# Expert stage: which earlier stores a slot waits for, and where the padding slots stand

### What does this kernel compute?

```python
logits = xt @ router_w.T + router_b
probs = jax.nn.softmax(logits, axis=-1)
topk_p, topk_i = lax.top_k(probs, TOP_K)          # TOP_K = 2 of 16 experts
...
def expert_step(acc, packed):
    w1e, b1e, w2e, b2e, ge = packed
    h = jax.nn.gelu(xt @ w1e.T + b1e, approximate=False)
    y = h @ w2e.T + b2e
    return (acc + y * ge[:, None], None)
```

### What does the change do?

The order of the slots is made anew. Every seventh position takes a padding slot for as long as any are left, and the others keep their order. For each slot the range of batches that its rows come from is worked out from the counts that each batch left behind (`cnt16` now keeps one row for each batch). A slot waits for a store only if that store belongs to one of the three slots before it, has another expert, and its range of batches meets the slot's own; stores of four or more slots back are always waited for. The table is now signalled in two parts: `table` (where to load, which expert) first, and `landing` (what to wait for), later. VectorE's chain has 34 linked steps in place of 12, and TensorE gets 15 one-column matmuls and three others.

```diff
+GAP = 7
+FAR = 65536.0
...
-                d.tensor_copy(cnt16[:], cnt[:, 0, :]).then_inc(pos_ready, 1)
+                d.tensor_copy(cnt16[:, f + 1, :], cnt[:, 0, :]).then_inc(pos_ready, 1)
...
             pool.wait_ge(rows_seen, B)
-            pool.wait_ge(table, 1)
+            pool.wait_ge(landing, 1)
             for j in range(SLOTS):
                 add_slot(j, j % RING)
...
+            link(d.tensor_scalar(spare[:], psO[:, 32:33], -1.0, float(SLOTS), ALU.mult, ALU.add))
...
+            link(d.tensor_scalar(seq, seventh[:], spare[:], None, ALU.min))
+            last = seq.rearrange("p (k r) -> p k r", r=GAP)[:, :, GAP - 1]
+            link(d.tensor_tensor(seq, iotaj[:], seq, ALU.subtract))
+            link(d.tensor_scalar(extra[:], seventh[:].rearrange("p (k r) -> p k r", r=GAP)[:, :, GAP - 1], spare[:], FAR,
+                                 ALU.is_lt, ALU.mult))
+            link(d.tensor_tensor(last, last, extra[:], ALU.add))
+            link(d.tensor_scalar(ind[0:E, 0, :], seq[0:E, :], tiles_f[0:E, 1:2], None, ALU.is_ge))
...
-            link(d.scalar_tensor_tensor(slot_f[:, 2, :], psS[:, 0:SLOTX], float(E), iotaj[:], ALU.is_equal, ALU.mult))
-            link(d.tensor_tensor(slot_f[:, 2, :], slot_f[:, 2, :], psS[:, SLOTX:2 * SLOTX], ALU.max))
...
+            d.tensor_copy(slot_i[:, 0, :], slot_f[:, 0, :]).then_inc(table, 1)
+            dve.wait_ge(held_sum, 1)
+            for c in range(2):
+                ins = d.scalar_tensor_tensor(cmp2[0:B - 1, c, :], psW[0:B - 1, 0:SLOTX], -float(c * (SLOT - 1)),
+                                             start_of[0:B - 1, :], ALU.add, ALU.is_le)
+            ins.then_inc(cmp_ready, 1)
+            d.memset(span[:, :, 0:RING], 0.0)
+            dve.wait_ge(span_sum, 1)
+            link(d.tensor_copy(span[:, 0:2, RING:], psW[:, 512:512 + 2 * SLOTX].rearrange("p (a j) -> p a j", a=2)))
+            lo, hi, ex = (span[:, c, RING:] for c in range(3))
+            for m in range(1, RING):
+                lo_m, hi_m, ex_m = (span[:, c, RING - m:RING - m + SLOTX] for c in range(3))
+                d.tensor_tensor(meet[:, 0, :], lo, hi_m, ALU.is_le)
+                link(d.tensor_tensor(meet[:, 1, :], lo_m, hi, ALU.is_le))
+                link(d.tensor_tensor(meet[:, 0, :], meet[:, 0, :], meet[:, 1, :], ALU.mult))
+                link(d.tensor_tensor(meet[:, 1, :], ex, ex_m, ALU.not_equal))
+                link(d.tensor_tensor(meet[:, 0, :], meet[:, 0, :], meet[:, 1, :], ALU.mult))
+                link(d.scalar_tensor_tensor(meet[:, 1, :], iotaj[:], 1.0 - m, meet[:, 0, :], ALU.add, ALU.mult))
...
             for k in range(RING):
                 ins = d.tensor_scalar(seen_i[:, k, :], slot_f[:, 2, :], float(RING - 1 - k), 32.0 / RING, ALU.add, ALU.mult)
             link(ins)
-            link(d.tensor_scalar(seen_i[:], seen_i[:], -32, 16, ALU.bitwise_and, ALU.bitwise_or))
+            d.tensor_scalar(seen_i[:], seen_i[:], -32, 16, ALU.bitwise_and, ALU.bitwise_or).then_inc(landing, 1)
             link.end()
-            d.tensor_copy(slot_i[:, 0, :], slot_f[:, 0, :]).then_inc(table, 1)
...
+            for f in range(1, B):
+                ins = t_.matmul(psW[0:E, f:f + 1], cnt16[:, f, :], ones16[:, 0:1], start=True, stop=True)
+            ins.then_inc(counts, 1)
```

More of the change, by code:

```diff
@@ L141, in build @@
         cnt = sb("cnt", [P, 2, E])
-        cnt16 = sb("cnt16", [P, E], BF16)
+        cnt16 = sb("cnt16", [P, B + 1, E], BF16)
         before16 = sb("before16", [P, P], BF16)
@@ L163, in build @@
         tiles_f = sb("tiles_f", [P, 2])
-        ind = sb("ind", [P, 2, SLOTX])
+        spare, extra = sb("spare", [P, 1]), sb("extra", [P, SLOTX // GAP])
         slot_f = sb("slot_f", [P, 3, SLOTX])
         slot_i = sb("slot_i", [P, 2, SLOTX], mybir.dt.int32)
+        seventh = sb("seventh", [P, SLOTX])
         fillrow = sb("fillrow", [P, E], mybir.dt.int32)
@@ L170, in build @@
         first_count = nc.dram_tensor("first_count", [1, RING], F32).ap()
+        held = wide_f[0:E, 0:B]
+        only, start_of = wide_f[0:E, 128:128 + SLOTX], wide_f[:, 256:256 + SLOTX]
+        cmp2 = wide_f[:, 384:384 + 2 * SLOTX].rearrange("p (a j) -> p a j", a=2)
+        span = wide_f[:, 768:768 + 3 * (SLOTX + RING)].rearrange("p (a j) -> p a j", a=3)
+        meet = wide_f[:, 1152:1152 + 3 * SLOTX].rearrange("p (a j) -> p a j", a=3)
+        ind = wide_f[:, 1536:1536 + 2 * SLOTX].rearrange("p (a j) -> p a j", a=2)
+        seq = wide_f[:, 1792:1792 + SLOTX]
         wstage = [wide_f[:, k * 1024:(k + 1) * 1024] for k in range(6)]
@@ L260, in build @@
         ch_tab = sem("ch_tab")
+        only_ready, held_sum, cmp_ready, span_sum, landing = (
+            sem("only_ready"), sem("held_sum"), sem("cmp_ready"), sem("span_sum"), sem("landing"))
         filled = sem("filled")
@@ L436, in _ @@
             g.memset(ones16[:], 1.0).then_inc(consts, 1)
-            g.memset(cnt16[:], 0.0).then_inc(consts, 1)
+            g.memset(cnt16[:, 0, :], 0.0).then_inc(consts, 1)
             link(g.memset(fill[:], 0.0))
@@ L759, in _ @@
             d.tensor_tensor(rows[:, A1LO, :], rows[:, A1LO, :], rows[:, A1HI, :], ALU.subtract).then_inc(setup_done, 1)
-            link = Link(dve, ch_setup, 0, 6)
+            link = Link(dve, ch_setup, 0, 7)
             link(d.tensor_tensor(v_all[:], xbs, xas, ALU.subtract))
@@ L767, in _ @@
             link(d.tensor_copy(spill[:], spilli[:]))
+            link(d.tensor_scalar(iotaji[:], iotaj[:], 1.0 / GAP, -(GAP // 2) / GAP, ALU.mult, ALU.add))
+            d.tensor_copy(seventh[:], iotaji[:])
             link(d.tensor_scalar(invalid[:], valid[:], -1.0, 1.0, ALU.mult, ALU.add))
@@ L1036, in _ @@
             body(B + 2, False, False, False, link)
-            link = Link(dve, ch_tab, 0, 12)
+            link = Link(dve, ch_tab, 0, 34)
             dve.wait_ge(counts, 1)
@@ L1046, in _ @@
             dve.wait_ge(tiles_sum, 1)
-            link(d.tensor_copy(tiles_f[0:E, 1:2], psO[0:E, 16:17]))
-            link(d.tensor_scalar(ind[0:E, 0, :], iotaj[0:E, :], tiles_f[0:E, 1:2], None, ALU.is_ge))
+            link(d.tensor_scalar(spare[:], psO[:, 32:33], -1.0, float(SLOTS), ALU.mult, ALU.add))
+            d.tensor_copy(tiles_f[0:E, 1:2], psO[0:E, 16:17])
+            link(d.tensor_scalar(seq, seventh[:], spare[:], None, ALU.min))
[5 more added lines that the diff above has]
+            link(d.tensor_scalar(ind[0:E, 0, :], seq[0:E, :], tiles_f[0:E, 1:2], None, ALU.is_ge))
             d.tensor_scalar(ind[0:E, 1, :], ind[0:E, 0, :], tiles_f[0:E, 0:1], None, ALU.mult).then_inc(ind_ready, 1)
+            d.tensor_copy(held[:, 1:B], psW[0:E, 1:B])
+            link(d.tensor_tensor(tiles_f[0:E, 1:2], tiles_f[0:E, 1:2], tiles_f[0:E, 0:1], ALU.subtract))
+            d.scalar_tensor_tensor(only, seq[0:E, :], tiles_f[0:E, 1:2], ind[0:E, 0, :], ALU.is_ge, ALU.subtract)\
+                .then_inc(only_ready, 1)
             dve.wait_ge(slot_sum, 1)
-            link(d.scalar_tensor_tensor(slot_f[:, 1, :], psS[:, SLOTX:2 * SLOTX], -1.0, iotaj[:], ALU.mult, ALU.add))
+            link(d.scalar_tensor_tensor(slot_f[:, 1, :], psS[:, SLOTX:2 * SLOTX], -1.0, seq, ALU.mult, ALU.add))
+            d.tensor_scalar(start_of, slot_f[:, 1, :], float(SLOT), None, ALU.mult)
             link(d.tensor_scalar(slot_f[:, 0, :], psS[:, 0:SLOTX], float(REGION / SLOT), None, ALU.mult))
@@ L1054, in _ @@
             d.tensor_scalar(slot_i[:, 1, :], slot_f[:, 1, :], float(SLOT), float(DUMMY), ALU.mult, ALU.min)
-            link(d.scalar_tensor_tensor(slot_f[:, 2, :], psS[:, 0:SLOTX], float(E), iotaj[:], ALU.is_equal, ALU.mult))
-            link(d.tensor_tensor(slot_f[:, 2, :], slot_f[:, 2, :], psS[:, SLOTX:2 * SLOTX], ALU.max))
+            d.tensor_copy(span[:, 2, RING:], psS[:, 0:SLOTX])
             link(d.tensor_scalar(slot_f[:, 0, :], psS[:, 0:SLOTX], float(E - 1), None, ALU.min))
+            d.tensor_copy(slot_i[:, 0, :], slot_f[:, 0, :]).then_inc(table, 1)
[16 more added lines that the diff above has]
+                link(d.scalar_tensor_tensor(meet[:, 1, :], iotaj[:], 1.0 - m, meet[:, 0, :], ALU.add, ALU.mult))
+                if m == 1:
+                    link(d.scalar_tensor_tensor(meet[:, 2, :], iotaj[:], 1.0 - RING, meet[:, 1, :], ALU.add, ALU.max))
+                else:
+                    link(d.tensor_tensor(meet[:, 2, :], meet[:, 2, :], meet[:, 1, :], ALU.max))
+            link(d.tensor_scalar(slot_f[:, 2, :], meet[:, 2, :], 0.0, None, ALU.max))
             for k in range(RING):
@@ L1254, in rank_of @@
                               mask[:, i, :].unsqueeze(1).broadcast_to([P, T - 1 - i, E]), start=False, stop=False)
-                t_.matmul(o, ones16[:], cnt16[:].unsqueeze(1).broadcast_to([P, T, E]), start=False, stop=True)\
+                t_.matmul(o, ones16[:], cnt16[:, f, :].unsqueeze(1).broadcast_to([P, T, E]), start=False, stop=True)\
                     .then_inc(rank_psum, 1)
@@ L1300, in _ @@
```

(11 more changed lines are left out.)

### What did one profiled run look like?

How to read it: one execution, slowest core, us unless ns; L and a number is a source line. 1 busy time by engine, 2 the same in 40 slices (tenths; PEclk the granted TensorE clock), 3 DMA queues, 4 the chain that set the end, 5 groups by cost and what they waited for, 6 DMA issues and landing times. The chain is left out here.

```text
span 1617.4 us, 30949 instructions
## 1 busy us (share of the span) xinstructions
PE 1395.7 (86%) x8791; PEld 1226.3 (76%) x8792; DVE 1160.8 (72%) x3417; ACT 620.7 (38%) x1543; POOL 956.5 (59%) x836
## 2 busy tenths in 40 slices
PE   0599999999999999999998999650998998898980
PEld 0488888888888888888887888540997888888880
DVE  3776778988988988989989986443665665565650
ACT  2123333323323323324323333320675665565650
POOL 2653434764764764764755752325676777777774
PEclk9999999999999999999999999865899999999995
DMA  7631221231222222322323210513344444444442
GB/s 207 190 80 43 74 65 49 83 88 48 86 76 58 88 64 69 89 57 74 91 53 78 81 41 20 160 30 104 54 73 59 66 66 61 62 66 63 66 61 26
DMA packets 115409, 119.99 MB, mean 74 GB/s; under 512 B 15758, under 2 KB 106091, under 8 KB 115179
## 3 DMA queue, kind: packets, MB, share of 16 engines
q1 hardware_dynamic: 74554, 84.50, 19.4%
q0 software_dynamic: 37664, 27.29, 11.9%
q10 hardware_dynamic: 3088, 6.98, 1.3%
HBM read 80.14 MB, written 38.58 MB: 73 GB/s over the span
## 5 line engine op out<-in xcount | busy, mean ns | idle before, releaser
L553 POOL DMA_INDIRECT out<-yr,destu x218 | 347.3, 1593 | 136.9 <-issue 68.8
L1159 PE MATMUL psM<-w4h,a3l 128*128 128x512 f32 x768 | 315.0, 410 | 47.2 <-DVE a3l L807 47.2
L1159 PE MATMUL psM<-w4h,a3h 128*128 128x512 f32 x768 | 301.2, 392 | 0.0
L1159 PE MATMUL psM<-w4l,a3h 128*128 128x512 f32 x768 | 300.0, 391 | 0.0
L493 POOL DMA_INDIRECT sorted_x<-xrow,posu x192 | 215.8, 1124 | 56.9 <-issue 54.4
L479 POOL TENSOR_TENSOR p<-c,vk 128x384 f32<-128x384 f32 x128 | 132.3, 1033 | 173.4 <-DVE pk L789 104.2
L1159 PEld LDWEIGHTS psM<-w4h,a3l 128*128 128x128 f32 x768 | 145.1, 189 | 72.9 <-issue 47.6
L1323 PE MATMUL psM<-xTh,a3l 128*128 128x256 f32 x436 | 135.5, 311 | 43.7 <-DVE xTl L1080 41.9
L824 DVE SCALAR_TENSOR_TENSOR dyp<-psM,v_all,dyp 128x128 f32<-128x128 f32 x576 | 165.3, 343 | 8.3 <-PE psM L1164 7.2
L708 ACT ACTIVATE hTc<-psM,biasc 128x256 f32<-128x256 f32 x436 | 170.2, 478 | 0.0
L1159 PEld LDWEIGHTS psM<-w4h,a3h 128*128 128x128 f32 x768 | 144.5, 188 | 32.4
(11 more groups left out here) (228 smaller groups left out, 3050.8 us busy)
## 6 DMA issues: line engine op xcount, KB each, us to landing
vk<-path_rows SPq DMA_DIRECT2D x64, 384.0 KB, 5.3
xg<-sorted_x SPq DMA_DIRECT2D x112, 132.0 KB
w_all<-w SPq DMA_DIRECT2D x2, 4096.0 KB, 15.9
vj<-path_rows SPq DMA_DIRECT2D x32, 192.0 KB
b1i<-path_rows SPq DMA_DIRECT2D x64, 96.0 KB
g1i<-path_rows SPq DMA_DIRECT2D x64, 96.0 KB
a1i<-path_rows SPq DMA_DIRECT2D x64, 96.0 KB
out<-h SPq DMA_DIRECT2D x16, 320.0 KB
```

Source lines behind the costliest of these rows:

```text
L553: g.indirect_dma_start(out=out, out_offset=bass.IndirectOffsetOnAxis(ap=destu[:, k, s:s + 1], axis=0), in_=yr[:, k, s * D:(s + 1) * D], in ...
L1159: t_.matmul(o, left, right[:, q, cols], start=first, stop=False)
```

### How long did it take before?

| | before |
|---|---|
| median of 3 runs | 1619.77 us |
| profiled execution, its time | 1619.65 us |
| its span in the trace | 1617.4 us |
| first store of a slot starts at | 1143.5 us |
| last store of a slot starts at | 1608.8 us |
| busy TensorE / VectorE / ScalarE / GpSimd, share of span | 86% / 72% / 38% / 59% |

### What happened to the run time?

Run time went down by 2.3%.

The changed kernel takes 1583.3 us (median of 4 runs, 1578.06 to 1585.77) against 1619.18 us before (median of 4 runs). The ratio is 0.9772, with a 95% interval from 0.9753 to 0.979: faster by 36 us.

A forecast was written before the change was run, and what follows sets the result against it. The prediction took GpSimd's 218 stores to set the end of the expert part: 1619.8 us less 40 us of waits plus 3 us lost to TensorE is 1583, leaned down to 1580 us, between 1566 and 1596.

The forecast's parts named there:

- The plain sum: Whole kernel: 1619.8 us before, less 40 us of waits, plus 3 us lost to TensorE, gives 1583 us.
- Some 23 waits, one at each of 15 changes of expert and about eight in the padding slots, 54 us: GpSimd's 218 stores before the change: some 54 us go to waits for landing, each about 2.3 us over the usual gap.
- Six waits left, 14 us, so 40 us go: GpSimd's stores after the change: an estimated six waits remain, costing 14 us, so 40 of 54 us are saved.
- A store two slots back has landed anyway: Expert part: a store lands in 3.3 us, with two stores between, so waiting for one two slots back is free.
- Most changes of expert stop waiting: Expert changes: first slot holds first batches, the slot before holds last ones, so most stop waiting; small experts still meet neighbours.
- 3 us of the gain lost to TensorE: Expert part: TensorE at 3.7 us a slot nearly ties 3.78 us for two stores, so 3 us of gain is lost.
- I lean a little lower, as padding slots no longer drain after TensorE: End of the expert part: padding slots no longer drain after TensorE, so the forecast goes from 1583 to 1580 us.
- The table work, about 8 us, costs nothing: Before the stores: some 30 added VectorE steps of 0.27 us run from 1105 us, hidden under scatters issued until 1126.
- A lower TensorE clock without pauses: Expert part, strongest way to be slower: clock near 0.8 makes a slot 4.4 us and the end about 1630 us.

### Why the prediction came out right, and where a term was off

The main cause: GpSimd issues 218 adding stores one behind the other and sets the pace of the whole expert part, and a wait for the store just before it adds 2.24 to 2.32 us to the usual gap of 0.30 us, wherever it stands. The change cut such waits from 23 to 5 and the idle time over the usual gaps from 53.5 to 12.6 us, by 40.9 us, and the span fell by 37.5 us. With every slot made to wait, the kernel took 1805.46 us with 241.4 us in 108 waits, 2.24 us each.

- The forecast was 1580 us, with a range of 1566 to 1596; 1583.3 us was measured. The plain sum, 1619.8 - 40 + 3 = 1583, hit it to the microsecond, and that is luck: its 3 us for TensorE were nought, and two terms that it lacked, a first store 2.2 us later and stores that took 1.1 us more in all, came to about the same. That the 40 us came true is not luck, as the next points show.
- "Some 23 waits, one at each of 15 changes of expert and about eight in the padding slots, 54 us": the trace of before has 23 waits at just those slots, 53.3 us, and a bit of 0.3 us at another. (218 stores at 1.59 us and 217 gaps of 0.30 us are 412 us and not 413, which changes nothing. The one wait that the forecast quoted, 2.42 us against 0.30, is 2.1 us over the usual gap; the mean of 2.3 us was right.)
- "Six waits left, 14 us, so 40 us go": there are five slots whose batches meet those of the slot just before, 11.5 us, and one gap of another kind, 1.15 us over the usual, which the last section explains in part. That is 12.6 us, so 40.9 us went. Four of the five stand at a padding slot or right behind one, where both slots hold the last batch, as the forecast had it. The fifth stands at the change to an expert of three slots; none of the three experts with two slots waits for the slot just before, though the forecast had named experts of one or two. So the number six was an estimate that came close, and not a count.
- "A store two slots back has landed anyway": by the reference's routing (which token goes to which expert), six slots of the changed kernel (23, 26, 72, 73, 84, 85) meet the slot two before and not the one just before, and none of them shows a gap over 0.45 us. In the kernel without the test by batches it is 19 such slots, of which 17 show none.
- "Most changes of expert stop waiting": this brought most of the gain. With the test by batches alone and the padding slots last, each waiting for the one before, the kernel took 1590.66 us with nine waits. The spread order without the test took 1632.88 us with 28 waits, more than before, as each padding slot in mid-stream then brings two waits. The order pays only together with the test.
- "3 us of the gain lost to TensorE": this term was mis-sized; it is nought within the measurement. With four matmuls of each slot left out the kernel took 1582.26 us, and the idle time between stores stayed (78.6 us against 78.8 with all matmuls). The forecast divided busy time of a stretch with stalls and a granted clock of 0.95 by the slots and got 3.7 us, nearly GpSimd's 3.78. Without stalls and at full clock it is 96.79 us for 27 slots, 3.6 us, against 3.72 for two stores of 1.56 us with their 0.30 us gaps. TensorE is the faster one of the two, by little, and runs ahead until the ring of four buffers is full.
- "I lean a little lower, as padding slots no longer drain after TensorE": this step was wrong. With the padding slots last the kernel took 7.4 us more, and its waits, nine in place of five, with no gap of the other kind, explain 7.9 us. Where the padding slots stand has no worth of its own when GpSimd sets the pace.
- "The table work, about 8 us, costs nothing": it was longer than forecast, as VectorE's chain for the table takes 15.8 us (1108.29 to 1124.06) in place of 6.0 us (1104.93 to 1110.89), 10 us more. It still hides, since GpSimd has scatters to issue until 1129.5. The first store does start 2.2 us later than before, a term that the sum lacked, but the delay is there ahead of the table work: the count that starts it is written at 1106.89 us in place of 1103.92. In the five profiles of kernels with the change or a variant of it, the last scatter starts between 1127.35 and 1130.57 us, against 1125.25 in the one profile of before. Whether something in the change does this in the first part was not tried and stays open.
- "A lower TensorE clock without pauses", the way to be slower, did not come: the granted clock rose from 0.95 to 0.97 in the stretch from 1200 to 1300 us, and from 0.98 to 1.00 from 1400 to 1500. With a wait at every slot, when TensorE paused most, it was 0.93 from 1200 to 1300 us (67.19 us busy) and 0.88 from 1300 to 1400 (72.13 us).

The Trainium skill, page "DMA: Bandwidth & Descriptors", section "Anatomy of one DMA — SWDGE (gpsimd) path", puts the fixed cost of such a DMA at about 2.0 us and says that most of it is the receipt of the write. The trace agrees in kind: a store landed 3.3 us after its start (median before), 1.56 us of which was the instruction, so some 1.7 us passed after it, and with the 0.71 us until the next one started this is the idle time of about 2.4 us. How much of the 1.7 us is the receipt and how much the moving of the rows, the trace does not separate. The end of the chain that ended last, in the kernel before (start, length, what):

```profile
1602.99 3.15 DMA out<-yr,destu
1606.21 0.71 issue
1606.93 1.55 POOL out L553
```

### What carries over to other kernels?

When one engine issues a long row of dependent DMAs, count its gaps by length and not by the named releaser, and look up in the data which slot each stands at: here the number of waits for the directly preceding store, times one price, named ahead the times of three variants to within 3, 3 and 8 us. Narrow each wait to the stores that really touch the same rows; where a store two slots back has to be waited for, the wait cost nothing here, because that store had landed. Reordering work that has no conflicts is worth only the waits that it removes, and without the narrow test it added some.

### What was not expected of the hardware?

TensorE was busy for 96.79 us of 100 and its weight loads for 92.46, while GpSimd showed 83.85, and yet GpSimd set the pace: with a third of the matmuls of the first product left out the kernel took 1582.26 us in place of 1583.3. GpSimd's 0.30 us between two stores is the least in all six profiles and is not counted as busy; with it, 54 stores of about 1.56 us fill the 100 us. The Trainium skill, page "Perfetto Trace Analysis", section "Identifying the Most-Contended Engine", names the engine with the highest occupancy as the one to work on, and warns that matmul busy time is a poor measure of how close TensorE is to its peak, with MFU (the arithmetic done as a share of the peak) and the share of weight loads as better ones. Here both of TensorE's shares are above GpSimd's and the run decides for GpSimd.

The gap of 1.45 us ahead of slot 57 in the changed kernel is no wait for a landing, though the profile names one. Before a slot's stores GpSimd's own sequencer (POOLq in the profile) reads four numbers of the table of waits, and from the first read's start to the last one's takes 1.64 us. In a stretch without waits these reads run ahead of the stores. After a wait the lead is gone, and the reads of the next slot start 0.23 us after the first store of the slot before; the usual gap still holds then. At slot 57, which stands two slots behind a wait, they start 1.14 us after it, at 1372.51 us where the store started at 1371.37. The first line is slot 57, the second slot 58, whose reads start 0.23 us after the store of 1376.24 us:

```profile
L559 POOLq TENSOR_LOAD <-seen_i x4: 287/288/292, 1372.5 to 1374.1; - x4
L559 POOLq TENSOR_LOAD <-seen_i x4: 284/288/299, 1376.5 to 1378.1; - x4
```

The gap came again in the kernel with less matmul work (1.46 us, reads 1.14 us late) and in the one with the spread order alone (1.83 us, reads 1.54 us late); with a wait at every slot the reads of slot 57 were 1.54 us late too, and in none of these kernels are those of another slot over 0.25 us late. With the padding slots last the reads of slot 57 ran 5.65 us ahead of that store, and there is no gap. What holds the sequencer up at that one place stays open, and so does the gap of 0.57 us at slot 84 before (0.59 us with the spread order alone).
